# Relation rows made inside the edge loop, in place of a relation stage

### What is the reference?

```python
def _layernorm(x, axis=-1, eps=1e-05):
    m = jnp.mean(x, axis=axis, keepdims=True)
    v = jnp.var(x, axis=axis, keepdims=True)
    return (x - m) / jnp.sqrt(v + eps)

# layer 3 (_L2): edge messages
e = jnp.concatenate((x_i, x_j - x_i), axis=1)
h = jnp.einsum('ec,oc->eo', e, W)
inv = bn_gamma * jax.lax.rsqrt(bn_var + BN_EPS)
h = h * inv + (bn_beta - bn_mean * inv)
h = h * jax.nn.sigmoid(h)
x_out = jax.ops.segment_sum(h, row, num_segments=N)
x = _layernorm(x + x_out)

# layer 4 (_L3): attention
h_proj = jnp.einsum('nd,rde->rne', h, relation_weight)
t_r = h_proj[etype, src]
h_r = h_proj[etype, dst]
att = jnp.sum(t_r * jnp.tanh(h_r + efeat), axis=-1)
...
msg = h[src] * a[:, None]
h_nb = jax.ops.segment_sum(msg, dst, num_segments=N)
out = leaky_relu((h + h_nb) @ res_w1.T) + leaky_relu(h * h_nb @ res_w2.T)
x = _layernorm(x + out)
```

### Which lines change?

The relation stage is taken out. After `take` has summed a block, VectorE now also makes its mean, variance and a first guess of the inverse root; GpSimd refines it by three Newton steps, norms the block and splits it into bf16 planes; TensorE turns the planes 5.5 steps after the statistics, into the free half of the sum bank of the other parity, VectorE copies them out, TensorE does one group of five matmuls per step, ScalarE copies product and node into the row buffer and issues the store of half a block. 15 more steps after the loop finish the last blocks. The rest pass goes ahead of the loop, the weights are split in the stage before it (`ends_stage`), two memsets go from GpSimd in the relation stage to VectorE in the next stage, and the attention loads the nodes. The array `sums` goes away; the live ranges of three weight buffers and `dst_digits` are shortened.

```diff
+        rel = plan.rel
+        w_raw, w_left = (ctx.enter_context(nc.sbuf_tensor(f"ends_w_{n}", [P, rel * D], F32)) for n in ("raw", "left"))
+        w_loaded, w_first, w_left_ready, w_second = sem("w_loaded"), sem("w_first"), sem("w_left"), sem("w_second")
...
+                    if g == len(parts) // 3:
+                        dve.wait_ge(w_first, 1)
+                        v.tensor_tensor(w_left[:, :], w_raw[:, :], first_w, ALU.subtract)
+                        dve.drain().then_inc(w_left_ready, 1)
+                    if g == 3 * len(parts) // 4:
+                        dve.wait_ge(w_second, 1)
+                        v.tensor_tensor(third_w, w_left[:, :], second_w, ALU.subtract)
...
+                    if g == len(parts) // 6:
+                        act.wait_ge(w_loaded, 32)
+                        nc.scalar.copy(first_w, w_raw[:, :])
+                        act.drain().then_inc(w_first, 1)
+                        nc.scalar.copy(mixed_w[0:D, :], first_w[0:D, :])
+                    if g == len(parts) // 2:
+                        act.wait_ge(w_left_ready, 1)
+                        nc.scalar.copy(second_w, w_left[:, :])
+                        act.drain().then_inc(w_second, 1)
+                        nc.scalar.copy(mixed_w[D:P, :], second_w[D:P, :])
...
-        self.sums = sb("sums", [BLK, plan.nb, D])
...
+        self.y = sb("y", [BLK, 2, 2, 2, D], bf16)
+        self.x_t, self.ident16 = sb("x_t", [P, 2, 2, P], bf16), sb("ident16", [P, P], bf16)
+        self.out = sb("out", [BLK, 2, plan.rel // 2, 2 * D])
...
+        self.back_ps = [chip.psum[:, (4 + s) * CHUNK + CHUNK // 2:(4 + s) * CHUNK + CHUNK // 2 + P].bitcast(bf16)
+                        .rearrange("p (k c) -> p k c", k=2) for s in range(2)]
+        self.product_ps = [chip.psum[0:BLK, (6 + t) * CHUNK:(7 + t) * CHUNK] for t in range(2)]
...
+    def tail(self, relate):
+
+        steps = 2 * self.GROUPS
+        loops = self.plan.nb // 2
+        for n in range(steps + 7):
+            relate(loops + n // steps, n % steps)
+
+    def there(self, b):
+
+        return not isinstance(b, int) or 0 <= b < self.plan.nb
+
+    def quarter(self, h, k, late):
+
+        at = k - late
+        if at >= 4:
+            return 2 * (h - 1), at - 4
+        return (2 * (h - 2) + 1, at) if at >= 0 else (2 * (h - 2), at + 4)
...
+    def gpsimd(self, pool):
+        nc, plan = self.nc, self.plan
+        g = nc.gpsimd
+
+        def node(h, s):
+            b = 2 * h + s
+            row = self.x[:, bass.ds(b, 1), :].rearrange("p o d -> p (o d)")
+            mean, var, root = self.mean_var[:, s, 0:1], self.var[:, s, :], self.scale[:, s, :]
+            pool.wait_ge(self.stats_ready, b + 1)
+            pool.nop(nofuse=True)
+            for _newton in range(3):
+                g.tensor_tensor(self.step1[:, :], root, root, ALU.mult)
+                pool.drain()
+                g.tensor_tensor(self.step1[:, :], self.step1[:, :], var, ALU.mult)
+                pool.drain()
+                g.tensor_scalar(self.step1[:, :], self.step1[:, :], -0.5, 1.5, ALU.mult, ALU.add)
+                pool.drain()
+                g.tensor_tensor(root, root, self.step1[:, :], ALU.mult)
+                pool.drain()
+            node = self.node[:, s, :]
+            g.tensor_scalar(node, self.whole[:, s, :], mean, root, ALU.subtract, ALU.mult)
+            pool.wait_ge(self.back, b + 1)
+            pool.nop(nofuse=True)
+            pool.drain()
+            y = self.y[:, s, :, :, :]
+            g.tensor_copy(y[:, 0, 0, :], node)
+            g.tensor_copy(row, node)
+            pool.drain()
+            g.tensor_tensor(self.left[:, :], node, y[:, 0, 0, :], ALU.subtract)
+            pool.drain()
+            g.tensor_copy(y[:, 0, 1, :], self.left[:, :])
+            pool.drain()
+            g.tensor_tensor(y[:, 1, :, :], broadcast(self.left[:, :], 1, 2), broadcast(y[:, 0, 1, :], 1, 2), ALU.subtract)
+            pool.drain().then_inc(self.y_ready, 1)
+
+        with pool.Fori(0, plan.nb // 2) as h:
+            for s in range(2):
+                node(h, s)
...
         def take(h, s):
+            b = 2 * h + s
+            if not self.there(b):
+                return
             dve.wait_ge(self.scattered, steps * h + (G * s + 2 * G))
             dve.nop(nofuse=True)
+            row = self.x[:, bass.ds(b, 1), :].rearrange("p o d -> p (o d)")
+            v.tensor_reduce(self.block[:, :], self.sum_ps[s][0:BLK, :].rearrange("p (k d) -> p d k", d=D), AX.X, ALU.add)
+            dve.drain().then_inc(self.added, 1)
+            v.scalar_tensor_tensor(out=self.whole[:, s, :], in0=self.block[:, :], scalar=self.cells.verdict[0:BLK, 0:1], in1=row,
+                                   op0=ALU.mult, op1=ALU.add)
+            dve.drain()
+            v.bn_stats(self.stats[:, :], self.whole[:, s, :])
+            dve.drain()
+            v.bn_aggr(self.mean_var[:, s, :], self.stats[:, :])
+            dve.drain()
+            v.tensor_scalar(self.var[:, s, :], self.mean_var[:, s, 1:2], LN_EPS, None, ALU.add)
+            dve.drain()
+            v.tensor_single_scalar(self.halved[:, :], self.var[:, s, :].bitcast(I32), 1, op=ALU.arith_shift_right)
+            dve.drain()
+            v.tensor_scalar(self.scale[:, s, :].bitcast(I32), self.halved[:, :], -1.0, ROOT_GUESS, ALU.mult, ALU.add)
+            dve.drain().then_inc(self.stats_ready, 1)
+
+        def turned(h, s):
             b = 2 * h + s
-            v.tensor_reduce(self.block[:, :], self.sum_ps[s][0:BLK, :].rearrange("p (k d) -> p d k", d=D), AX.X, ALU.add)
-            dve.drain()
-            v.scalar_tensor_tensor(out=self.sums[:, bass.ds(b, 1), :].rearrange("p o d -> p (o d)"), in0=self.block[:, :],
-                                   scalar=self.cells.verdict[0:BLK, 0:1],
-                                   in1=self.x[:, bass.ds(b, 1), :].rearrange("p o d -> p (o d)"), op0=ALU.mult, op1=ALU.add)\
-                .then_inc(self.added, 1)
+            if not self.there(b):
+                return
+            dve.wait_ge(self.back, b + 3)
+            dve.nop(nofuse=True)
+            if not isinstance(b, int) or b >= 2:
+                dve.wait_ge(self.product, self.quarters * (b - 1))
+                dve.nop(nofuse=True)
+            v.tensor_copy(self.x_t[:, s, :, 0:BLK], self.back_ps[1 - s][:, :, 0:BLK]).then_inc(self.xt_ready, 1)
+
+        def relate(h, k):
+            if k in (1, 5):
+                turned(h - 2 + k // 4, 1 - k // 4)
+            if k == 2:
+                take(h - 1, 1)
...
+            if k in (1, 5):
+                turned(h - 2 + k // 4, 1 - k // 4)
+            if k == 2:
                 take(h - 1, 1)
             if k == 6:
...
+        def relate(h, k):
+            b, q = self.quarter(h, k, 3)
+            if not self.there(b):
+                return
+            half, part = divmod(q, 2)
+            act.wait_ge(self.product, self.quarters * b + q + 1)
+            act.nop(nofuse=True)
+            if part == 0:
+                if isinstance(b, int) and b == 0:
+                    act.wait_ge(self.pad_stored, 32)
+                else:
+                    act.wait_ge(self.out_stored[half], 32 * b)
+                    act.nop(nofuse=True)
+            into = self.out[:, half, part * self.per:(part + 1) * self.per, :]
+            nc.scalar.copy(into[:, :, 0:D], self.product_ps[part].rearrange("p (r d) -> p r d", d=D)).then_inc(self.taken, 1)
+            own = self.x[:, bass.ds(b, 1), :].rearrange("p o d -> p (o d)")
+            nc.scalar.copy(into[:, :, D:2 * D], broadcast(own, 1, self.per))
+            if part == 1:
+                act.drain()
+                rows = self.out_rows[b][half]
+                for at, to in pieces(BLK):
+                    act.dma_start(rows[at:to], self.out[at:to, half, :, :]).then_inc(self.out_stored[half], 16)
+
         def body(h, k, first, last):
             message(h, k)
             if not (first and k < 1):
                 second_part(*self.before(h, k, 1))
+            relate(h, k)
...
             if g == 0:
                 pe.wait_ge(self.added, 2 * h + s + 1)
+                pe.nop(nofuse=True)
+                pe.wait_ge(self.xt_ready, 2 * h + s + 1)
             pe.nop(nofuse=True)
...
+        def turn(h, s):
+            b = 2 * h + s
+            if not self.there(b):
+                return
+            pe.wait_ge(self.y_ready, b + 1)
+            pe.nop(nofuse=True)
+            pe.wait_ge(self.added, min(b + 4, plan.nb + 2) if isinstance(b, int) else b + 4)
+            pe.nop(nofuse=True)
+            for k in range(2):
+                last = nc.tensor.transpose(self.back_ps[1 - s][:, k, 0:BLK], self.y[:, s, k, :, :].rearrange("p k d -> p (k d)"),
+                                           self.ident16[0:BLK, 0:BLK])
+            last.then_inc(self.back, 1)
+
+        def products(b, q, s):
+            pe.wait_ge(self.xt_ready, b + 4)
+            pe.nop(nofuse=True)
```

(171 more changed lines are left out.)

155 lines of the change are left out of this document (removed).

### Where does the old version spend its time?

One profiled execution on the slowest core, in us unless ns is written; L12 is line 12 of the kernel. 1 busy time (PEld: TensorE's weight loads), 2 busy tenths in 40 slices (PEclk: granted clock), 3 DMA queues, 4 the chain that ended last, 5 costly groups with the idle time before them and its releaser, 6 DMA issues. The chain is left out here.

```text
span 5408.4 us, 151735 instructions
## 1 busy us (share of the span) xinstructions
PE 3848.2 (71%) x53685; PEld 3301.3 (61%) x53685; DVE 4189.4 (77%) x6976; ACT 2044.7 (38%) x3339; POOL 1608.2 (30%) x1667
## 2 busy tenths in 40 slices
PE   4728888789938867888884985666666666666664
PEld 4627777568837756888882325555555555555554
DVE  7779999556688878999996337777777777777775
ACT  0016666422210014666662433333333333333331
POOL 0020000000000000000001007777777777777770
PEclk9999999789969988999996995555555555555556
DMA  1013323235616636777773986555555555555551
GB/s 34 0 46 133 129 126 133 98 133 219 226 64 221 222 115 183 214 214 213 214 213 93 397 341 149 143 144 141 144 142 142 143 141 143 143 141 145 143 141 18
DMA packets 740003, 830.96 MB, mean 154 GB/s; under 512 B 602168, under 2 KB 610085, under 8 KB 714354
## 3 DMA queue, kind: packets, MB, share of 16 engines
q1 hardware_dynamic: 685942, 719.39, 42.7%
q0 software_dynamic: 53984, 110.54, 8.2%
HBM read 636.82 MB, written 192.88 MB: 153 GB/s over the span
## 5 line engine op out<-in xcount | busy, mean ns | idle before, releaser
L2610 POOL DMA_INDIRECT a_srow<-relations,a_idx x1616 | 1550.7, 960 | 493.9 <-issue 492.7
L2755 PE MATMUL psum<-a_planes,a_hot 128*128 128x64 bf16 x12120 | 755.4, 241 | 57.6 <-DVEq L2636 53.2
L2755 PEld LDWEIGHTS psum<-a_planes,a_hot 128*128 128x128 bf16 x12120 | 685.6, 129 | 109.0 <-issue 81.1
L911 PE MATMUL psum<-lin_planes,lin_counts 125*128 125x192 bf16 x7650 | 670.4, 248 | 11.1 <-ACT lin_counts L848 5.6
L911 PEld LDWEIGHTS psum<-lin_planes,lin_counts 125*128 125x128 bf16 x7650 | 640.2, 99 | 23.8 <-issue 13.9
L2787 PE MATMUL psum<-a_weight,a_srow 128*65 128x40 f32 x3232 | 394.0, 309 | 298.9 <-ACT a_weight L2731 298.9
L749 DVE TENSOR_TENSOR lin_room<-lin_hot_iota,lin_cur 125x1024 bf16<-125x1024 bf16 (+1 forms) x742 | 581.8, 855 | 22.7 <-issue 16.2
L2787 PEld LDWEIGHTS psum<-a_weight,a_srow 128*65 128x65 f32 x3232 | 370.6, 229 | 325.2 <-issue 325.2
L2722 ACT CAST a_planes<-psum 128x768 bf16<-128x768 f32 x202 | 161.4, 799 | 1017.2 <-DVEq L2631 1007.3
L848 ACT CAST lin_counts<-psum 128x500 bf16<-128x500 f32 (+1 forms) x689 | 410.3, 710 | 285.4 <-PE psum L893 281.3
L1987 PE MATMUL psum<-e_now,e_lines 125*128 125x64 bf16 x8100 | 476.4, 193 | 42.9 <-DVE e_lines L1869 40.9
(11 more groups left out here) (418 smaller groups left out, 7034.0 us busy)
## 6 DMA issues: line engine op xcount, KB each, us to landing
e_lines<-edge_keys SPq DMA_DIRECT2D x200, 832.0 KB, 5.1
lin_counts<-count_store SPq DMA_DIRECT2D x100, 1600.0 KB, 6.2
relations<-r_rows SPq DMA_DIRECT2D x49, 2048.0 KB, 6.3
count_store<-lin_counts SPq DMA_DIRECT2D x50, 1600.0 KB, 5.2
a_win<-relations SPq DMA_DIRECT2D x808, 96.0 KB
a_keys<-pair_keys SPq DMA_DIRECT2D x202, 256.0 KB, 4.1
a_ef<-in_edge_attr_dram SPq DMA_DIRECT2D x201, 256.0 KB
a_srow<-relations,a_idx POOLq DMA_INDIRECT x1616
```

The source lines that it names most:

```text
L911: last = self.nc.tensor.matmul(lin.sum_ps[s], lin.counts[0:BLK, s, h, :], lin.planes[0:BLK, h, :], start=(h == 0), stop=(h == plan.nb - 1))
L2610: pool.indirect_dma_start(out=srow[:, b, j, 0:2 * D], out_offset=None, in_=table, in_offset=bass.IndirectOffsetOnAxis(ap=idx[:, b, j:j + 1 ...
L2755: last = nc.tensor.matmul(head_ps[b][:, j * D:(j + 1) * D], hot[:, b, c, j * P:(j + 1) * P], planes[:, b, k, q, c, :], start=(c == 0 and k ...
```

### What were the times without the change?

| | |
|---|---|
| time, median of 3 runs | 5404.1 us (5403.22 to 5435.45) |
| the profiled execution's own time | 5410.17 us |
| its span in the trace | 5408.4 us |
| mean granted TensorE clock | 0.764 |
| busy: TensorE, VectorE, ScalarE, GpSimd | 3848.2, 4189.4, 2044.7, 1608.2 us |
| DMA, mean over the span | 154 GB/s, 830.96 MB |

### What was expected?

The prediction took TensorE to bound the edge loop at 20.6 us per block. Removed work, loop growth and costs outside the loop plus handoffs gave 5404 - 342 + 175 + 87 = 5324 us, range 5270 to 5430 us.

### Faster or slower?

The kernel now needs 0.93% more time.

The kernel after takes 5457.5 us (median of 10 runs, 5440.88 to 5470.36), the kernel before 5404.1 us (5400.42 to 5435.45): ratio 1.0093, 95% interval 1.0076 to 1.0109. Forecast were 5324 us, faster; it is slower by 53 us.

What follows compares the result with a forecast made beforehand.

Steps and rivals of the forecast that it cites:

- 342 us between the last block sum and the next stage: Between edge loop and attention: rest pass, layer norm, nodes' memory trip, weight splitting and relation stage go, saving 342 us.
- about 40 us of drain: After the edge loop: the last blocks pass through statistics, turn, products and stores, adding about 40 us.
- TensorE becomes the bound of the loop: Edge loop: TensorE, at 20.6 us per block, sets the pace in place of VectorE, which rises to 18.7 us.
- the period grows by 3.5 us: Edge loop: four groups of five matmuls (5.15 us) and two turns (0.2 us) lengthen each block, 175 us over 50 blocks.
- the stretch of 17.15 us: Edge loop before: taken as one block's period, with VectorE busy 16.94 us and TensorE 15.29 us of it.
- The 1.5 us more on VectorE: Edge loop, per block: statistics and the copy of the turned planes add an estimated 1.5 us to VectorE.
- handoffs in the loop: Edge loop: lost handoffs between engines add about 15 us in all.
- some 20 us of rest pass and weights: Ahead of the loop: the rest pass adds about 12 us, the weights' splitting in the stage before about 8 us.
- 12 us for the memsets: Outside the loop: the two large memsets, now on VectorE, add about 12 us.
- GpSimd could set the pace: Edge loop: eighteen small GpSimd operations take 24 us per block, loop grows 340 us, about 5475 us; no chance of its own.
- the DMA engines would be near full: Edge loop: DMA engines carry 18.2 of 20.6 us per block, near full but not over.
- the ways to the slower side: Edge loop: slow GpSimd operations or, less strongly, tight DMA engines; slower by over 1% had a chance of 0.14.

### Why was the prediction wrong?

The main cause of the slower time: TensorE's loop in the edge stage grew from 1498 to 1619 instructions and lay, by chance, at a bad place against the pages of 256 instructions (16 KB) in which they are loaded, so that 15 of 21 passes loaded the instructions again and TensorE stood still for about 8 us of a 48 us pass. With the same loop body moved by half a page (64 one-column matmuls executed once ahead of the loop) the kernel took 5274.6 us in place of 5457.5 us, so 183 us of the measured time are these stalls and the lower clock that goes with them; with the body moved by a whole page they were back, at 5467.0 us. Without them the kernel is 131 us faster than the kernel before. With two of thirteen cells of every fetch done in fewer, wider matmuls, and so 1491 instructions in the body, the kernel took 5286.5 us. The kernel before, with as long a body at the same place in a page and nothing of the change, rose from 5402.7 to 5506.3 us; with the long body at the other place it stayed at 5406.1 us. That it takes a body that touches eight pages and not seven is inferred.

Point by point, the kernel with the moved body being the one in which the forecast mechanism runs undisturbed:

- That 342 us between the last block sum and the next stage go, and about 40 us of drain come in their place: right. 343.2 us became 41.0 us, 38.7 us with the moved body.
- That TensorE becomes the bound of the loop with the five-matmul groups: right. With the moved body it was busy 600.0 of 600 us, where VectorE had been with 592.3 us.
- That the period grows by 3.5 us, 175 us over 50 blocks: too much, in the base and in the term. The forecast took the stretch of 17.15 us for one block. The block sums before come every 15.96 us; TensorE works 14.2 us of these (28.4 in two periods). With the moved body blocks come every 18.6 us on average, 137.5 us more in all, and every 18.8 us once the loop is under way. Behind one another in the relation stage the groups had cost 5.15 us per block; here TensorE's block grew by some 4.6 us in all (18.8 less 14.2). The 1.5 us more on VectorE were right: 15.8 us of a period became 17.2 us, from its busy times of 592.3 and 550.1 us in 600 us.
- That handoffs in the loop cost 15 us more: there was no such loss; TensorE had no idle time left in the loop.
- That outside the loop some 20 us of rest pass and weights come before it: right, 19.3 us with the moved body. Of 12 us for the memsets, 7.6 us remain visible behind it, because VectorE had waited there for a gather for 8.2 us before.
- That GpSimd could set the pace with 24 us per block, at 1.3 us per operation: it did not. Its operations of one value per partition took 0.8 us, and it was busy 460.8 of 600 us, some 14.5 us per block.
- That the DMA engines would be near full, not over: right, 0.93 of the stretch, and between 2200 and 3000 us no engine waited for a transfer. Nor is their load the cause of the stalls: in the kernel after they carried less, 0.80, and the kernel before, with the long body at that place, stalled with none of the added transfers.

The step that failed is the sentence that the new work makes TensorE's period 3.5 us longer, and that this is all that the loop pays: 175 us, plus 15 for handoffs. The sum counted the work of the added instructions and had no term for their space. In the kernel after the loop paid 300.6 us: 137.5 us of work, as the kernel with the moved body has them, and 163 us that come with the stalls, 121 us of them idle time of TensorE in the fifteen passes; that is the profiled execution, and the median lies 17 us above it. Undisturbed, the change would have done better than forecast, by some 50 us: the loop pays 137.5 us where 190 us were forecast. A term for the space could not have been sized from the trace of before, where the loop loads no instructions at all; but that the loop holds 1500 of them, unrolled over two blocks, and that the change adds a twelfth, could be read from the code, and should have stood among the ways to the slower side.

The Trainium skill, Runtime: NRT & Kernel Launch, section Instruction fetch mechanics, gives TensorE 128 KiB, 2048 instructions, filled in blocks of 16 KiB or 256 instructions, and says that a long kernel need not fit, since the sequencer streams it. The packets of 16 KB agree (3.10 MB in 189). That a taken branch out of a window of two pages forces a load, as that section of the Trainium skill says, is not what the trace shows: the loop of the kernel before branches back over 1498 instructions, and between 2200 and 2800 us no packet was loaded. By that section the memory has eight blocks; against the seven pages that stay by the inference above, one block would be left for what comes next, and no run here shows that.

### What carries over to other kernels?

When instructions are added to a long unrolled loop, count the loop's instructions on each engine, not only their time; if "issue" idles of microseconds appear between operations that wait for nothing, look at the instruction queue's packets before looking for contention. Test it by moving the loop by half a page (here 128 instructions) with harmless instructions ahead of it: that changes next to nothing else, and if the time jumps, shorten the body (fewer unrolled steps) and do not leave it to where it happens to lie. A kernel that comes out slower for such a reason is not yet a verdict on the idea: here the same computation was 131 us faster, and not 53 us slower, once the body lay elsewhere.

### What did the hardware show beside that?

- The granted clock went with the stalls: in the kernel after it was 0.89 on average in a stretch of 48 us with 7 instruction packets, 1.00 (2.4 GHz) in one of 39 us with 2 packets. So it did throughout the loop: 0.86 to 0.93 in the fifteen passes with 8 to 10 packets, 1.00 in the six with one. TensorE's busy time in the fifteen was 39.1 to 41.2 us, and 37.6 us per pass in the kernel with the moved body. What the clock alone cost was not measured apart.

```profile
2374.00:2422.00 48.00, 40.34 (x771) 33.88 (x768) 33.60 (x48) 27.93 (x41) 24.59 (x37) 0.89 0.75 229
2470.00:2509.00 39.00, 38.51 (x800) 32.25 (x797) 35.21 (x49) 29.15 (x42) 28.29 (x37) 1.00 0.93 285
```

- GpSimd's smallest operations (125 partitions, one value) took 0.19 us with VectorE idle, in the drain after the loop, and mostly 0.8 us beside VectorE in the loop. In the loop it was decided by who started first: of 324 such operations between 2200 and 2800 us, the 64 that started while VectorE was idle took 0.19 to 0.20 us, the 260 that started beside a running VectorE operation 0.77 to 1.02 us. In the line of after below, min and median stand side by side:

```profile
L1935 POOL TENSOR_SCALAR e_step<-e_step x150: 192/777/1002, 2129.9 to 3206.7; 125x1 f32<-125x1 f32 x150
```

The Trainium skill, SBUF — State Buffer, section SBUF: two separate sides, says that VectorE and GpSimd share one pair of ports, and that whichever starts first, a GpSimd operation or a VectorE operation in a two-port mode or with two inputs in SBUF, holds it for its whole instruction. The trace agrees: the added 0.6 us are less than the 1.0 us of one of VectorE's large operations, and those that started first were not held up. No run here took VectorE's work away.

- A matmul of one column, with its weight load, took TensorE about 35 ns: eight of them after every step of the kernel before raised its busy time from 534.1 to 575.6 us in 600 us, over about 1,200 of them.
